# Layer 3 of a graph network: the maximum per node by a fenced scan along the sorted edges, and the transposed one-hot from rows in DRAM

### Which function is being tuned?

```python
_o = jnp.argsort(dst, stable=True); src = src[_o]; dst = dst[_o]
...
h = (x @ W.T).reshape(N, H, OUT)              # N=6250, H=4, OUT=32
a_src = (h * att_src).sum(-1); a_dst = (h * att_dst).sum(-1)
alpha = leaky_relu(a_src[src] + a_dst[dst], 0.2)      # self loops are appended
amax = segment_max(alpha, dst, num_segments=N)
ex = exp(alpha - amax[dst])
denom = segment_sum(ex, dst, num_segments=N)
out = segment_sum(h[src] * (ex / denom[dst])[:, :, None], dst, num_segments=N)
```

### What does the change do?

Within a pair the edges are now read in the order of their destination, and `spread_phase` writes two more tables to DRAM, plus one more list: each pair's 256 node numbers as a bf16 row (`loc_rows`), a row of 257 marks that are very low where the node changes (`fences`), and for each edge whether it is its node's last in the pair (`final`). In the loop of layer 3:

- The transposed one-hot is no longer turned on TensorE and copied by ScalarE. SyncE loads the half's 2048 node numbers to all 128 partitions, and one VectorE comparison with the partition's number gives it.
- The scores are packed in one copy, turned by two transposes, and one scan of 32 rows (8 pairs by 4 heads) by 256 edges gives the running maxima, which start again at each fence. The value at each node's last edge is kept, turned back by two transposes, and a matmul with the one-hot, five columns wide, brings it to its node (`sum_tops`). The comparison matrix, its bf16 parts and the reduction are gone.
- GpSimd only gathers; VectorE multiplies the rows by the weights. The sums of all eight pairs fit in PSUM at once.
- The drop of the old maximum is worked on VectorE from the scan, without the second read of `seg`.

For edges that come unsorted, `rank_phase` gets a sort in two passes in place of one, within the same branch; it also gets two small matmuls and two copies that run in either case.

```diff
 # l3_edges, SyncE
+    def loc_of(pair, s):
+        sp.dma_start(locs[:, s], loc_rows[bass.ds(pair, PAIRS), :].rearrange("(o q) k -> o (q k)", o=1).broadcast_to([P, HALF * P])).then_inc(loc_got[s], 16)
+    def marks_of(pair, s):
+        sp.dma_start(marks[:, s], fences[bass.ds(pair, PAIRS), :].unsqueeze(1).broadcast_to([PAIRS, HEADS, BY_PAIR])).then_inc(mark_got[s], 16)
 # GpSimd, per half
-    weigh(R * i + h, h)
-    gather(R * i + (h + 3), (h + 3) % R)
+    pool.wait_ge(staged, R * i + (h + 4))
+    pool.wait_ge(summed, 3 * R * i + (3 * h + 1))
+    gather_half(nc, pool, c["table"], stage[:, s], rows[:, s], got[s], W)
 # TensorE, per half
-    turn(m, s, 1)
-    score(m, s, 0)
-    total((h + 3) % R, range(6), summed_six)
-    turn(m, s, 2); score(m, s, 1); turn(m, s, 3); score(m, s, 2)
-    spread(n, h)
-    total((h + 3) % R, (6, 7), summed_two)
-    begin(m + 1, (s + 1) % R + R)
-    score(m, s, 3)
+    sum_tops(n + 1, (h + 1) % 2, (h + 1) % R)
+    spread(n, h % 2)
+    turn_packed(n + 2, h % 2)
+    pe.wait_ge(added, 16 * n + 1)
+    total(n, h)
+    turn_tops(n + 2, h % 2)
 # VectorE
-    def reduce(m, q):
-        nc.vector.tensor_reduce(best[:, q], psQ[:, q % 2].rearrange("p s (k e) -> p k s e", k=HEADS), AX.XY, ALU.max)
+    def top(m, b, s, marks_at):
+        nc.vector.tensor_tensor_scan(climbed[:, b, :], marks[:, s, 0:2 * P], psP[0:K, 0:2 * P], 0.0, ALU.add, ALU.max)
+        nc.vector.scalar_tensor_tensor(tops[:, b].rearrange("p s k -> p k s"), marks[:, s, 1:BY_PAIR].rearrange("p (k s) -> p k s", s=2), 0.0,
+                                       climbed[:, b, :].rearrange("p (k s) -> p k s", s=2), ALU.is_lt, ALU.mult)
+    def turn(m, b, s, loc_at):
+        nc.vector.tensor_scalar(turned[:, b, :], locs[:, s, :], number[:], None, ALU.is_equal)
+    def weigh(n, h):
+        f = features(rows[:, h])
+        nc.vector.tensor_tensor(f, f, bc(heads(rows[:, h])[:, :, :, HEAD_DIM:HW], [P, HALF, HEADS, HEAD_DIM]), ALU.mult)
 # VectorE, per half
-    onehot(nc, c, oh[:, (h + 2) % R], tile_of(i, h + 2))
-    # eight times reduce, eight times add, score, split, drop, raise_max
+    turn(n + 1, (h + 1) % 2, (h + 1) % R, ring_at(i, h + 1))
+    hot_of((h + 2) % R, tile_of(i, h + 2), 0, HALF // 2, False)
+    raise_max(n + 1, (h + 1) % 2, first_of(i, h + 1))
+    pack(n + 2, h % 2, (h + 2) % R, rows_at(i, h + 2))
+    hot_of((h + 2) % R, tile_of(i, h + 2), HALF // 2, HALF // 2, True)
+    score(n, h)
+    top(n + 2, h % 2, (h + 2) % R, ring_at(i, h + 2))
+    weigh(n, h)
+    add(n, h % 2, blocks)
```

More of the change, by code:

```diff
@@ L212, in rank_phase @@
         fetching, fetched, putting, put, passed = (sem() for _ in range(5))
+        asked, answered, given, hearing, stored, reloading = (sem() for _ in range(6))
         assert ET % G == 0 and E_LAST % 2 == 0
@@ L252, in _ @@
                 act.dma_start(after[P - 1:P, E_LAST - 2:E_LAST - 1], ins["dst"][E - 1:E].rearrange("(p t) -> p t", p=1)).then_inc(loaded, 16)
+                for k in range(2):
+                    act.wait_ge(answered, k + 1)
+                    nc.scalar.copy(flat(sums[:]), ps[:, 2, 0:2 * P]).then_inc(given, 1)
             @block.gpsimd
@@ L256, in sort_by_dst @@
                 def sort_by_dst(n):
-                    one, sums = pos, (scan, after[:].bitcast(F32))
+                    one, turns = pos, (scan, after[:].bitcast(F32))
                     at, got = place, addr
-                    ch = GuardedChain(pool, pool_chain, passed, start=n)
[L262 to L290, removed]
+                    steps = [1 << k for k in range(ET.bit_length())]
@@ new lines, in sort_by_dst, with same_loc, same_block @@
+                    widths = [-(-ET // (1 << k)) for k in range(ET.bit_length() + 1)]
+                    folds = [(w, half) for w, half in zip(widths, widths[1:]) if w > half]
+                    edges = ins["edge_attr_128"]
+                    def same_loc(lp, b):
+                        lp.link(nc.gpsimd.tensor_copy(bcol[:], keyno[:, bass.ds(b, 1)]))
+                        lp.link(nc.gpsimd.tensor_scalar(one[:], blkf[:], bcol[:], None, ALU.is_equal))
+                    def same_block(lp, b):
+                        below_next = turns[1][:]
+                        lp.link(nc.gpsimd.tensor_copy(bcol[:], keyno[:, bass.ds(b, 1)]))
+                        lp.link(nc.gpsimd.tensor_scalar(bcol[:], bcol[:], float(P), None, ALU.mult))
+                        lp.link(nc.gpsimd.tensor_scalar(one[:], dst_f, bcol[:], None, ALU.is_ge))
+                        lp.link(nc.gpsimd.tensor_scalar(bcol[:], bcol[:], float(P), None, ALU.add))
+                        lp.link(nc.gpsimd.tensor_scalar(below_next, dst_f, bcol[:], None, ALU.is_lt))
+                        lp.link(nc.gpsimd.tensor_tensor(one[:], one[:], below_next, ALU.mult))
@@ new lines, in rank_by_key @@
+                    def rank_by_key(keys, same, ask, n):
+                        alone = 2 if same is same_loc else 6
+                        per_key = alone + len(folds) + 1
+                        with pool.Fori(0, keys) as b:
+                            lp = GuardedChain(pool, pool_chain, passed, start=b * per_key + n)
+                            same(lp, b)
+                            for w, half in folds:
+                                lp.link(nc.gpsimd.tensor_tensor(one[:, 0:w - half], one[:, 0:w - half], one[:, half:w], ALU.add))
+                            lp.link(nc.gpsimd.tensor_copy(held[:, bass.ds(b, 1)], one[:, 0:1]))
+                            assert lp.n == per_key
+                        n += keys * per_key
+                        pool.sem_inc(asked, 1)
+                        pool.wait_ge(given, ask + 1)
+                        pool.sem_inc(hearing, 1)
+                        ch = GuardedChain(pool, pool_chain, passed, start=n)
+                        ch.link(nc.gpsimd.memset(at[:], 0.0))
+                        ch.link(nc.gpsimd.memset(held[:, 0:1], 0.0))
+                        ch.link(nc.gpsimd.tensor_copy(held[:, 1:P], sums[:, 1, 0:P - 1]))
+                        now, then = held[:], moved[:]
+                        for d in (1, 2, 4, 8, 16, 32, 64):
+                            ch.link(nc.gpsimd.tensor_copy(then[:, 0:d], now[:, 0:d]))
+                            ch.link(nc.gpsimd.tensor_tensor(then[:, d:P], now[:, d:P], now[:, 0:P - d], ALU.add))
+                            now, then = then, now
+                        ch.link(nc.gpsimd.tensor_tensor(sums[:, 0], sums[:, 0], now, ALU.add))
+                        n += ch.n
+                        per_key = alone + 4 + 2 * len(steps)
+                        with pool.Fori(0, keys) as b:
+                            lp = GuardedChain(pool, pool_chain, passed, start=b * per_key + n)
+                            lp.link(nc.gpsimd.tensor_copy(ocol[:], sums[:, 0, bass.ds(b, 1)]))
+                            same(lp, b)
+                            now = one[:]
+                            for k, d in enumerate(steps):
+                                then = turns[k % 2][:]
+                                lp.link(nc.gpsimd.tensor_copy(then[:, 0:d], now[:, 0:d]))
+                                lp.link(nc.gpsimd.tensor_tensor(then[:, d:ET], now[:, d:ET], now[:, 0:ET - d], ALU.add))
+                                now = then
+                            lp.link(nc.gpsimd.tensor_scalar(now, now, ocol[:], None, ALU.add))
+                            lp.link(nc.gpsimd.tensor_tensor(now, now, one[:], ALU.mult))
+                            lp.link(nc.gpsimd.tensor_tensor(at[:], at[:], now, ALU.add))
+                            assert lp.n == per_key
+                        n += keys * per_key
+                        ch = GuardedChain(pool, pool_chain, passed, start=n)
+                        ch.link(nc.gpsimd.tensor_scalar(got[:], at[:], -1.0, None, ALU.add))
+                        return n + ch.n
@@ L294, in put_columns @@
[L294 to L300, removed]
+                        lp.link(nc.gpsimd.tensor_copy(edge_no[:], src[:, bass.ds(i * G, G)]))
@@ L346, in _ @@
                 prefix(1)
+                for k in range(2):
+                    pe.wait_ge(asked, k + 1)
+                    if k:
+                        pe.wait_ge(given, k)
+                    nc.tensor.matmul(ps[:, 2, 0:P], below[:], held[:], start=True, stop=True)
+                    nc.tensor.matmul(ps[:, 2, P:2 * P], ones[:], held[:], start=True, stop=True).then_inc(answered, 1)
             @block.vector
@@ L576, in _ @@
                     nc.tensor.matmul(psT[:, g % 2, 0:count * P], c["ones"][:], flat(oh[:, g % 2, 0:count, :]), start=True, stop=True).then_inc(laid, 1)
+                pe.wait_ge(kept, 1)
+                pe.wait_ge(evacuated, 4 * NH + 2)
+                for g in range(QC):
+                    if g >= 2:
+                        pe.wait_ge(loc_kept, g - 1)
+                    for k in range(2):
```

(150 more changed lines are left out.)

346 lines of the change are left out of this document (173 added, 173 removed).

### Where does the old version spend its time?

One profiled execution on the slowest core, in us unless ns is written; L12 is line 12 of the kernel. 1 busy time (PEld: TensorE's weight loads), 2 busy tenths in 40 slices (PEclk: granted clock), 3 DMA queues, 4 the chain that ended last, 5 costly groups with the idle time before them and its releaser, 6 DMA issues. The chain is left out here.

```text
span 13963.3 us, 179318 instructions
## 1 busy us (share of the span) xinstructions
PE 6988.2 (50%) x45422; PEld 5932.3 (42%) x45423; DVE 7883.1 (56%) x24143; ACT 3103.5 (22%) x7509; POOL 7093.6 (51%) x7083
## 2 busy tenths in 40 slices
PE   1004434433333368878788422222245777777775
PEld 0003333332333256666666322222234555555554
DVE  4982222226888866666666422222247777777775
ACT  0002222221222134444444100000012222222222
POOL 0007777772000056565655377777705666666664
PEclk9996666666666689999999666666657777777776
DMA  0205555553332233332333322222312111111115
GB/s 17 106 19 161 158 158 159 158 157 105 77 79 75 63 81 82 79 83 79 81 81 79 43 53 53 53 53 53 51 14 44 36 36 35 36 36 35 36 35 38
DMA packets 1124365, 1004.00 MB, mean 72 GB/s; under 512 B 256777, under 2 KB 964318, under 8 KB 1123937
## 3 DMA queue, kind: packets, MB, share of 16 engines
q0 software_dynamic: 250368, 580.54, 17.1%
q1 hardware_dynamic: 873564, 420.06, 11.5%
q10 hardware_dynamic: 132, 0.83, 0.0%
HBM read 715.61 MB, written 285.23 MB: 72 GB/s over the span
## 5 line engine op out<-in xcount | busy, mean ns | idle before, releaser
L793 POOL DMA_INDIRECT buf<-node_rows,buf x3504 | 3346.8, 955 | 2298.0 <-issue 1082.9
L793 POOL DMA_INDIRECT buf<-node_rows_ln,buf x1728 | 1684.7, 975 | 2823.5 <-ACT buf L1137 1702.8
L519 POOL DMA_INDIRECT edge_rows_by_src<-buf x1728 | 1670.4, 967 | 551.0 <-issue 526.3
L786 DVE TENSOR_SCALAR buf<-buf 128x128 f32<-128x128 f32 x6976 | 1427.2, 298 | 189.2 <-issue 144.1
L807 PE MATMUL psum<-buf 128*128 128x129 f32 x3456 | 642.8, 371 | 1663.2 <-DMA buf<-node_rows,buf 1663.2
L807 PEld LDWEIGHTS psum<-buf 128*128 128x128 f32 x3456 | 623.6, 284 | 1682.4 <-DMA buf<-node_rows,buf 876.3
L823 PE MATMUL psum<-buf 128*128 128x128 f32 x3456 | 617.8, 324 | 1430.6 <-DVE buf L786 1424.8
L817 DVE TENSOR_TENSOR buf<-buf,psum 128x129 f32 x864 | 251.5, 291 | 1605.8 <-PE psum L807 1497.8
L1776 DVE TENSOR_REDUCE buf<-psum 128x4 f32<-128x1024 f32 x872 | 1030.4, 1216 | 186.9 <-PE psum L1707 185.7
L823 PEld LDWEIGHTS psum<-buf 128*128 128x128 f32 x3456 | 499.5, 170 | 1460.6 <-issue 1329.6
L1704 PE MATMUL psum<-buf 128*128 128x512 bf16 x1744 | 809.2, 464 | 429.3 <-DVE buf L1776 414.2
(11 more groups left out here) (282 smaller groups left out, 15052.7 us busy)
## 6 DMA issues: line engine op xcount, KB each, us to landing
buf<-edge_rows_by_src SPq DMA_DIRECT2D x114, 1056.0 KB, 8.5
buf<-edge_rows_by_src SPq DMA_DIRECT2D x110, 1024.0 KB
buf<-in_edge_attr SPq DMA_DIRECT2D x864, 128.0 KB
buf<-node_rows,buf POOLq DMA_INDIRECT x3504
edge_rows_by_src<-buf SPq DMA_DIRECT2D x139, 260.0 KB, 2.6
edge_rows_by_src<-buf POOLq DMA_INDIRECT x1728
buf<-node_rows_ln,buf POOLq DMA_INDIRECT x1728
buf<-records_by_dst SPq DMA_DIRECT2D x864, 4.0 KB
```

The source lines that it names most:

```text
L519: nc.gpsimd.indirect_dma_start(rows, bass.IndirectOffsetOnAxis(ap=at[:, h, t:t + 1], axis=0), st[:, h, t, :], None).then_inc(scattered[h], 16)
L786: last = nc.vector.tensor_scalar(oh[:, t, :], c["iota"][:], c["loc"][:, bass.ds(tile0 + t, 1)], None, ALU.is_equal)
L793: nc.gpsimd.indirect_dma_start(rows[:, t, 0:used], None, table, bass.IndirectOffsetOnAxis(ap=stage[:, t:t + 1], axis=0)).then_inc(sem, 16)
```

### How fast was the old version?

| | |
|---|---|
| time, median of 3 | 13964.6 us (13964.1 to 13968.88) |
| profiled execution, its own time | 13965.02 us |
| span of its trace | 13963.3 us |
| busy: PE, PE weight load | 6988.2 us (50%), 5932.3 us (42%) |
| busy: VectorE (DVE), ScalarE (ACT), GpSimd (POOL) | 7883.1 us (56%), 3103.5 us (22%), 7093.6 us (51%) |
| mean granted TensorE clock | 0.748 of full speed |

### Faster or slower?

The kernel now needs 6.3% less time.

The changed kernel took 13082.9 us (median of 8 runs, 13067.5 to 13095.7), the one before 13965.7 us in the same comparison: a ratio of 0.9367, with a 95% interval from 0.9357 to 0.9377, so 883 us less. The prediction was 13,040 us.

A forecast was written before the change was run, and what follows sets the result against it. VectorE was taken to bound layer 3's loop before and after, GpSimd's gathers close behind. From 30.7 to 22 us over 108 halves: 13,965 - 940 + 30 gives 13,055 us; forecast 13,040 us, between 12,860 and 13,280.

The forecast's parts named there:

- one ring, of VectorE, TensorE and ScalarE: Layer 3's loop before: VectorE the busiest engine, busy some 23 us of about 30.5 us per half, waiting most of the rest.
- the sum: Whole kernel: 13,965 us less 940 us saved in layer 3's loop plus 30 us of added cost gives 13,055 us.
- GpSimd's floor: Layer 3's changed loop: GpSimd only gathers, 16 gathers taking 20.4 us per half; at this floor the kernel takes about 12,870 us.
- VectorE's 22 us per half: Layer 3's changed loop: 19.9 us of VectorE steps plus about 2 us of waits, the predicted limit, closely followed by GpSimd.
- 2 us allowed for all waits: Layer 3's changed loop, per half: VectorE waiting for TensorE's first three sums after the weighting, and for semaphores.
- the 19.9 us reckoned: Layer 3's changed loop, VectorE per half: one-hots, additions, comparison, weighting, scan and selection, raising the maximum, pack and score.
- the comparison of 2048: Layer 3's changed loop: added VectorE comparison, 2048 elements wide, at 1.07 ns per element, 2.2 us per half.
- the 30.7 us per half: Layer 3's loop before: starting time per half, falling to 22 us over 108 halves to save about 940 us.
- The new tables and two more matmuls, 30 us uncovered: New tables in the earlier phase and two extra matmuls: some 30 us added once, not hidden behind other work.
- The strongest way to end slower: Layer 3's loop: 512 KB broadcast load delays comparison or gather transfers to 31.5 us per half, 14,080 us; slower overall had chance 0.02.

### Why was the prediction right, and where its reasons were wrong?

The kernel got faster by 883 us, 13082.9 us against 13,040 us forecast. The main cause is that the loop of layer 3 fell from 30.9 to 23.0 us per half, 877 us between its first and last addition, because the change shortened two rings at once that had both stood at 30 to 31 us: VectorE's with TensorE, by taking out the reductions and the scoring, and GpSimd's, which had to wait for its list of rows and to multiply between the gathers. In the kernel before, narrowing the reductions alone saved 92 us, copying the list early alone 116 us, and both together 567 us. Putting only the multiplication back on GpSimd in the changed kernel cost 695 us of the 883 us.

- What bounds the loop before: the prediction named one ring, of VectorE, TensorE and ScalarE with VectorE as its busiest engine, and put VectorE's waits into it. This step was wrong, though the sum did not suffer: a second ring, through GpSimd, was as long. Of VectorE's waits 1.6 us per half were for gathered rows; with 8 us of reductions per half taken away they grew to 6.5 us, and the half still took 30.1 us. The prediction never looked at GpSimd's waits, 382 us of 2000 us for one small copy that ScalarE issues behind other work of the half.
- Why the sum held nevertheless: it did not subtract the removed work from the old time, but added up the new loop and set it against GpSimd's floor. Had the change removed only the reductions, the same reading of the old loop would have promised up to 11 us per half, where narrowing them gave 0.8 us.
- VectorE's 22 us per half: right in size, though by terms that cancelled, which was luck. With half of the gathers off GpSimd the changed loop ran at 22.5 us. In that run VectorE waited 3.1 us per half for the sums and 1.2 us for the maxima spread back to the edges, against 2 us allowed for all waits; what remains, 18.2 us for its work with the gaps, is less than the 19.9 us reckoned. One such term: the comparison of 2048 took 1.33 us in the changed kernel instead of 2.2 us.
- GpSimd's floor of 20.4 us per half, just under VectorE: mis-sized, and so the order of the two limits was wrong. GpSimd holds the loop at 23.0 us, half a microsecond above VectorE's ring. Sixteen gathers of 0.94 us with 0.30 us between them are 19.9 us; VectorE's two 2048-wide instructions stretch the gathers that start under them (in one half, one by 1.7 us and one by 0.8 us), so that the mean gather is 1088 ns: 16 x 0.144 = 2.3 us more per half. The waits for other engines, 58 us in 2000 us, are the rest. With those instructions in pieces the mean gather fell from 1088 to 974 ns.
- The sums themselves: the 30.7 us per half that the saving starts from stands in none of the rows, which give 30.5 us (30.9 us was measured between the additions). By its own numbers the gather floor gives about 12,880 us and not 12,870, and the sum gives 13,055 us where 13,040 us was forecast. All of this is small beside the range.
- The new tables and two more matmuls, 30 us uncovered: mis-sized. In the phase that writes the tables GpSimd's first scatter of edge rows began at 1051.3 us instead of 1046.0 us and its last at 3249.5 us instead of 3241.8 us, 8 us later; the tables were written between 3204 and 3214 us, while the scatters still ran. At the start of layer 3's additions no cost can be told any more: it lay between 10,558 and 10,562 us in four traces of the kernel before and its edits, and between 10,539 and 10,569 us in four of the changed kernel and its edits.
- The strongest way to end slower, that the broadcast of 512 KB per half would hold up the transfers: it did not happen. In the changed loop VectorE waits 38.5 us in 2000 us for gathered rows, 22.2 us of them in the last 200 us, and at about 70 GB/s gathers go back to 974 ns when the wide instructions are gone.

The Trainium skill, "SBUF — State Buffer", section "SBUF: two separate sides", states that VectorE and GpSimd share a port pair that one of them holds for a whole instruction; on VectorE's side that is an instruction in a mode that uses both ports, or one with two inputs from SBUF, the latter only against a GpSimd instruction that reads SBUF. It adds that GpSimd cannot write the descriptors of its DMAs while it is locked out. The trace agrees that the whole instruction holds: a gather that began at 12010.16 us under the multiplication ended at 12012.84 us, 0.81 us after the multiplication did, and took 2.68 instead of 0.94 us. It differs in one point. Further down the section says that a `tensor_tensor`, which this multiplication is, was not seen to stall DMAs, and infers a reason for it; here it stalled a gather, and for longer than the comparison did (2.68 against 1.70 us).

### What carries over to other kernels?

Before pricing the removal of work from the busiest engine, follow the waits of every other engine around the loop: where two rings have nearly the same length, shortening one gives little, and only a change to both pays, here 567 us against 92 and 116 us. An engine that only issues gathers should not also stand in the chain that consumes them, and should not get its lists from a queue that is behind that chain. When work moves to VectorE, price what its wide instructions do to the gathers, and what cutting them would cost VectorE itself.

### What did the runs show of the hardware that was not expected?

- A 2048-wide VectorE instruction stretches a gather that starts under it, from 0.94 us to 2.68 us for a multiplication of two SBUF tensors and to 1.70 us for a comparison of one. In the other direction, in the kernel before, a cast of 64 numbers took 3.61 us while GpSimd's multiplication ran, and 0.21 us in another half where it did not meet it. Two casts of each half can meet it; they took 1453 and 1124 ns on average, so about 2.2 us of what reads as VectorE's busy time per half was standing still. With the multiplication put back on GpSimd in the changed kernel, a selection of 32x256 took 3.93 us under it instead of 0.59 us. The lines of the cast, from the kernel before:

```profile
12410.65 3.60 POOL L1608 TENSOR_TENSOR buf<-buf 128x2048 f32<-128x2048 f32 x1 [1.50 <-ACT buf L1668]
12410.71 3.61 DVE L1765 CAST buf<-buf 128x64 bf16<-128x64 f32 x1 [0.58 <-DMA buf<-node_rows,buf]
```

- The comparison of 2048 bf16 numbers with one number per partition, written as f32, took 1329 ns, 0.65 ns per element, where a multiplication of two f32 tensors of that size took 2296 ns.
- TensorE's granted clock in layer 3's loop fell from 0.77 to 0.62 of full speed in the stretch from 12,000 us, though TensorE's busy time rose from 140 to 155 us of 200 us. Single stretches show the two levels of 1.2 and 2.4 GHz. In the kernel before, 24 matmuls that sum the rows began at 12422.86 us, with TensorE busy up to them; the granted clock was 1.00 and they took 2.92 us. In the changed kernel 32 of them began at 12012.17 us, after TensorE had stood still 4.21 us for the multiplication; the granted clock was 0.58, mostly the lower level, and they took 6.40 us, 0.20 us each instead of 0.12 us. VectorE waits for these sums, so the lower clock should lengthen its ring; how much it costs, and why the clock fell, was not tried. On average such a matmul took 310 ns before and 373 ns after:

```profile
L1722 PE MATMUL psum<-buf 128*128 128x132 f32 x3208 | 478.7, 310 | 3.0 <-DVE buf L1813 3.0
```

```profile
L1837 PE MATMUL psum<-buf 128*128 128x132 f32 x3264 | 615.9, 373 | 459.6 <-DVE buf L1907 459.6
```
